# RWKV stage of a two-layer network: the division moved to GpSimd, the tanh kept in PSUM, TensorE's and ScalarE's order shifted

## The chip, the cores and the metric

The kernel runs on one core of one Trainium2 chip. The metric is the device time of one execution in microseconds (us), lower is better. A core has TensorE (matrix products, PE in the profile), VectorE (DVE), ScalarE (ACT), GpSimd (POOL) and SyncE (SP, which only issues transfers here). Each engine takes its instructions strictly in the order in which they are written; engines meet through semaphores that one counts up and another waits for. TensorE's clock is granted at one of two levels, 1.2 or 2.4 GHz, and the profile shows which.

## The reference, cut to what matters

Four sub-layers follow each other, each with a residual and a layer norm: attention with 16 heads, a mixture of 8 routed and 2 shared experts, an RWKV time-mixing layer, and a second mixture of experts. The change is in the third, which works on 4 batches of 512 tokens with 128 features, and on 1024 channels:

```python
R = _time_interp(x, EPS_R) @ Wr.T + br        # K and V likewise
W = -relu(time_decay) * t_rem
e = exp(clip(W + K, -20, 10))
eu = exp(clip(U + K, -20, 10))
A = shift(cumsum(e * V)) + eu * V
B = shift(cumsum(e)) + eu
out = (sigmoid(R) * (A / B)) @ Wo.T + bo
```

The running sums go over the tokens. The sigmoid is made from a tanh, as 0.5 (1 + tanh(R/2)), and the division by B as a product with exp(-ln B).

## The kernel before, in words

The four sub-layers stand one after the other, each with its own program per engine. The RWKV stage keeps channels on the 128 partitions and tokens along the free dimension. Its 1024 channels are 8 tiles of 128, times 4 batches: 32 tiles, numbered n = 0 to 31, each 128x512 numbers in 32 bit. There is no planner: the order on each engine is the order of its code.

For a tile n, in the order of the data:

- TensorE (`project`): the key K (L1111), the receptance R (L1116), the value V (L1121) with its bias (L1122), and the decay, which is added onto K in the same PSUM bank (L1125). K has two banks, V two, R one.
- ScalarE (`tile`): exp of K plus U (eu, L1203) between K and the decay; tanh of R into SBUF (L1207, four buffers); exp of K with the decay (ew, L1210).
- VectorE (`sums`): clips both exponentials at once (L1284), the running sum of ew (L1288), both products with V (L1293), the running sum of the first (L1296). One tile later it multiplies the numerator with 1 + tanh (`gate_sum`, L1304), six tiles later it divides (`divide`, L1311).
- GpSimd: adds up the numerator (`add_num`, L1050) and the denominator (`add_den`, L1057). `add_num` of tile n-1 also waits until VectorE has clipped tile n.
- ScalarE, once for four tiles, after tile 5, 9, 13, ... 29: the logarithm of four denominators at once (`logs`, L1215) and exp of its negative (`invert`, L1220). Logarithm and exp need different function tables, so each is led by a table load.
- TensorE (`output`, L1134): eight tiles later, 4 products of the divided tile with Wo.

Between these tiles lies the work of the batches, placed by numbers such as `RESIDUAL_AT` (after which tile a step comes): the interpolation of the next batch on VectorE (L1278), the residual and norm of a batch that is done (L1318, L1328), its routing logits on TensorE (L1148), the choice of two experts on VectorE (`top_two`, L1338 ff.), the places of its tokens (`find_slots`, L1363 ff.), and 8 scattering transfers on GpSimd (L1073). After the tile loop the last batch goes through the same steps, and then the last sub-layer begins.

Names in the profile: `sc` is the PSUM tensor whose six banks hold K, V, R and a bank of ones; `lent` holds weights; `num` and `den` numerator and denominator; `tail` the sum of the output products.

Of the kernel before, what the change touches and what calls it, by code (L numbers as in the profile page):

```python
# [21 lines left out]
ALU = mybir.AluOpType  # L22
# [3 lines left out]
P = 128  # L26
# [57 lines left out]
EDEEP, TH_DEEP, LAG = 3, 4, 6  # L84
# [19 lines left out]
def network(nc, a, out):  # L104

    top = ExitStack()
    with top:
# [109 lines left out]
        xn_turned, now_kept = sem("xn_turned"), sem("now_kept")  # L217
# [766 lines left out]
        with ExitStack() as three:  # L984
# [11 lines left out]
            th = [sb(f"th{u}", [P, S], ctx=three) for u in range(TH_DEEP)]  # L996
# [7 lines left out]
            kb_, vb_, rb_, ones = (bank[0], bank[1]), (bank[2], bank[3]), bank[4], bank[5]  # L1004
# [10 lines left out]
            MIX_AT, SCALE_AT = 4 - CT, 3 - CT  # L1015
            RESIDUAL_AT, APPLY_AT, TURN_AT, KEEP_AT = 14, 15, 17, 18
# [25 lines left out]
            def _(pool):  # L1042
# [39 lines left out]
                for n in range(NTILE):  # L1082
                    b = batch_at(n, APPLY_AT)
                    if b is not None:
                        norm_on_pool(pool, 3, b)
                    if n:
                        add_num(n - 1)
                    add_den(n)
                    for i in range(2 * TB):
                        b = batch_at(n, SCATTER_AT + i // 2)  # L1090
                        if b is not None:
                            scatter(b, i)
# [10 lines left out]
            def _(pe):  # L1103
                def project(n):
                    b, c, w = n // CT, n % CT, n % 2
                    cs = slice(c * P, (c + 1) * P)
# [4 lines left out]
                    pe.matmul(kb_[w], w_rwkv["k"][:, cs], mix[b % 2]["k"][:, :], start=True, stop=True).then_inc(k_ready, 1)  # L1111
                    if n:
                        pe.wait_ge(th_ready, n)
                    if c == 0:
                        pe.wait_ge(mixed, 3 * b + 2)
                    pe.matmul(rb_, w_rwkv["r"][:, cs], mix[b % 2]["r"][:, :], start=True, stop=True).then_inc(r_ready, 1)  # L1116
                    if n >= 2:
                        pe.wait_ge(prod_ready, n - 1)
                    if c == 0:
                        pe.wait_ge(mixed, 3 * b + 3)  # L1120
                    pe.matmul(vb_[w], w_rwkv["v"][:, cs], mix[b % 2]["v"][:, :], start=True, stop=False)  # L1121
                    pe.matmul(vb_[w], lead[:, cs], times[:, 1, :], start=False, stop=True).then_inc(v_ready, 1)  # L1122

                    pe.wait_ge(eu_ready, n + 1)
                    pe.matmul(kb_[w], lead[:, cs], times[:, 0, :], start=False, stop=True, skip_group_check=True)\  # L1125
                        .then_inc(kw_ready, 1)

                def output(n):
                    b, c = n // CT, n % CT
                    if c == 0:  # L1130
                        pe.wait_ge(tail_read[3], b)
                    pe.wait_ge(y_ready, n + 1)
# [31 lines left out]
                for n in range(NTILE):  # L1164
                    project(n)
                    if n >= CT:
                        output(n - CT)
                    for at, what in ((TURN_AT, turn_norm), (LOGITS_AT, logits), (COUNTS_AT, counts)):
                        b = batch_at(n, at)
                        if b is not None:  # L1170
                            what(b)
                b = B - 2
# [14 lines left out]
            def _(act):  # L1187
                act.wait_ge(setup, 2)

                def scale(b):  # L1190
# [3 lines left out]
                    for q in "krv":  # L1194
                        nc.scalar.mul(scaled[q][:, :], x_pad[:, b, 2:S + 2], 1.0 - MIX[q]).then_inc(scaled_ready, 1)

                def tile(n):
# [6 lines left out]
                    act.wait_ge(r_ready, n + 1)  # L1204
                    if n >= TH_DEEP:
                        act.wait_ge(gated_ready, n - TH_DEEP + 1)
                    nc.scalar.activation(th[n % TH_DEEP][:, :], rb_, ACT.Tanh, bias=brh[:, c:c + 1], scale=0.5)\  # L1207
                        .then_inc(th_ready, 1)
                    act.wait_ge(kw_ready, n + 1)
                    nc.scalar.activation(e_wu[n % EDEEP][:, 0, :], kb_[w], ACT.Exp, bias=col("bk", c)).then_inc(ew_ready, 1)  # L1210

# [32 lines left out]
                for n in range(NTILE):  # L1244
# [12 lines left out]
                    if b is not None:  # L1257
                        copy_rows(b)
                        weigh(b)
                last = NTILE // HALF - 1  # L1260
# [10 lines left out]
            def _(dve):  # L1271
                def interpolate(b):

                    if b >= 2:
                        dve.wait_ge(v_ready, (b - 1) * CT)
                    for k, q in enumerate("krv"):
# [4 lines left out]
                def sums(n):  # L1281
# [9 lines left out]
                    if n >= 2:  # L1291
                        dve.wait_ge(num_ready, n - 1)
                    nc.vector.tensor_tensor(prods[w][:, :, :], e[:, :, :], vb_[w].unsqueeze(1).to_broadcast([P, 2, S]),  # L1293
                                            ALU.mult).then_inc(prod_ready, 1)
                    dve.wait_ge(prod_ready, n + 1)
# [3 lines left out]
                def gate_sum(n):  # L1299
# [4 lines left out]
                    nc.vector.scalar_tensor_tensor(num[:, c, :], th[n % TH_DEEP][:, :], 1.0, num[:, c, :], ALU.add, ALU.mult)\  # L1304
                        .then_inc(gated_ready, 1)

                def divide(n):
# [3 lines left out]
                    nc.vector.tensor_tensor(num[:, c, :], num[:, c, :], den[:, c, :], ALU.mult).then_inc(y_ready, 1)  # L1311
# [90 lines left out]
                for n in range(NTILE):  # L1402
                    sums(n)
                    if n:
                        gate_sum(n - 1)
                    if n >= LAG:
                        divide(n - LAG)
# [386 lines left out]
```

## Time and profile before

| | us |
|---|---|
| median of 3 runs | 669.66 |
| lowest and highest run | 667.57 and 670.19 |
| the profiled execution, its own time | 670.72 |
| its span, first to last instruction | 668.9 |
| granted TensorE clock over the span | 0.874 |
| busy: PE, DVE, ACT, POOL | 481.5, 447.0, 280.4, 217.2 |

The RWKV stage begins at about 262 us, its tile loop runs from 272.5 to 468 us on VectorE, and the last sub-layer starts its transfers at 513 us. The averages of the whole span say little about this stage: TensorE is at its busiest in the last sub-layer, VectorE here. In the rows of the trace the first number is the start in us from the span's start, the second the duration in us; a bracket at the end tells how long the engine was idle before, and whom it waited for. Instructions of one engine overlap a little, so the pitch from start to start is what a step costs on a busy engine, not its duration.

### The profile page before, as it was taken

The page shows a single profiled execution, that of the slowest core. Times are in us where ns is not written, and L with a number is a line of the kernel's source. Part 1 is how long each engine was busy: PE and PEld are TensorE (multiplying, and loading weights), DVE is VectorE, ACT ScalarE, POOL GpSimd, SP SyncE. Part 2 cuts the span into 40 slices and gives each one's busy share as a digit, 9 for nine tenths or more (in the row PEclk, how much of TensorE's full clock was granted, in tenths as well). Part 3 has the DMA queues.
Part 4 walks back from the last instruction along what each step waited for, and adds up shares of the span by engine and source line. Part 5 has one row for each costly group of instructions (what it writes and reads, how often), then busy time and mean ns, then how long its engine had stood idle before and what let it go on. Part 6 is the DMA issues. An engine that isn't in the chain of part 4 may idle for free. (4 is left out here: it accounts for less than half of the span.)

```text
span 668.9 us, 10067 instructions
## 1 busy us (share of the span) xinstructions
PE 481.5 (72%) x2851; PEld 311.1 (47%) x2861; DVE 447.0 (67%) x1154; ACT 280.4 (42%) x359; POOL 217.2 (32%) x203
## 2 busy tenths in 40 slices
PE   6788778884859984868776867773720699999920
PEld 3333434342435553323342433432720699999910
DVE  2757787674586653699999999999450244444448
ACT  2677776672311222666676665562210122222200
POOL 1620020102171111344443448448433033333321
PEclk9869999798779997899989989986555799999975
DMA  5697443000500001400000000000004577777552
GB/s 191 177 234 186 113 121 87 1 1 0 205 0 0 1 1 39 124 1 0 0 1 0 1 4 20 9 3 26 25 21 127 161 230 233 233 233 234 161 138 63
DMA packets 38728, 57.05 MB, mean 85 GB/s; under 512 B 6780, under 2 KB 27260, under 8 KB 38676
## 3 DMA queue, kind: packets, MB, share of 16 engines
q1 hardware_dynamic: 36388, 51.87, 26.9%
q0 software_dynamic: 2304, 4.74, 2.1%
q8 instruction: 17, 0.28, 0.2%
q14 instruction: 19, 0.16, 0.1%
HBM read 46.09 MB, written 11.56 MB: 86 GB/s over the span
## 5 line engine op out<-in xcount | busy, mean ns | idle before, releaser
L1576 PE MATMUL sc<-xe,w_now 128*128 128x128 f32 x640 | 80.8, 280 | 1.1 <-DVE xe L1627 1.1
L1576 PEld LDWEIGHTS sc<-xe,w_now 128*128 128x128 f32 x640 | 76.2, 195 | 2.0 <-DVE xe L1627 1.8
L1627 DVE TENSOR_SCALAR xe<-tail,dom 128x128 f32<-128x128 f32 x40 | 14.0, 351 | 86.6 <-PE tail L1566 86.6
L1549 POOL DMA_INDIRECT y_rows<-y_out,place x40 | 38.2, 956 | 94.4 <-DVE y_out L1646 94.1
L279 POOL TENSOR_TENSOR rstd<-var_e,m_half 128x4 f32<-128x4 f32 x12 | 13.7, 1138 | 169.9 <-DVE var_e L261 169.9
L1050 POOL TENSOR_TENSOR num<-sum_ev,prods 128x512 f32<-128x512 f32 x32 | 40.6, 1269 | 80.6 <-issue 30.5
L1610 ACT ACTIVATE sil<-sc 128x512 f32<-128x512 f32 x40 | 23.9, 597 | 99.1 <-PE sc L1576 99.1
L1134 PE MATMUL tail<-lent,num 128*128 128x128 f32 x256 | 42.6, 323 | 25.1 <-DVE num L1311 17.0
L1134 PEld LDWEIGHTS tail<-lent,num 128*128 128x128 f32 x256 | 38.5, 230 | 34.0 <-DVE num L1311 23.0
L474 PE MATMUL sc<-q_st,k_st 72*128 72x512 bf16 (+3 forms) x256 | 48.4, 324 | 5.7 <-DMA k_st<-k_split 4.6
L1121 PE MATMUL sc<-mix_v,lent 128*128 128x512 f32 x64 | 36.5, 653 | 13.4 <-DVE prods L1293 12.8
L565 ACT ACTIVATE lent<-sc 128x1280 f32<-128x1280 f32 x32 | 38.0, 1244 | 16.0 <-PE sc L474 16.0
L1057 POOL TENSOR_TENSOR den<-sum_e,e_wu 128x512 f32<-128x512 f32 x32 | 40.7, 1272 | 8.6 <-DVE sum_e L1288 8.6
L1585 PE MATMUL sc<-w_all,hid 128*128 x320 | 42.4, 275 | 0.0
L1073 POOL DMA_INDIRECT x_sorted<-x_row,slot x32 | 33.6, 1050 | 24.7 <-DVE slot L1378 14.9
L565 ACT ACTIVATE probs<-sc 128x1280 f32<-128x1280 f32 x32 | 38.0, 1245 | 7.2 <-PE sc L474 7.1
L1111 PE MATMUL sc<-mix_k,lent 128*128 128x512 f32 x64 | 36.8, 659 | 4.6 <-DMA thr<-in_thr 4.6
L1288 DVE TENSOR_TENSOR_SCAN sum_e<-sc,e_wu 128x511 f32<-128x511 f32 x32 | 39.1, 1221 | 1.1
L1296 DVE TENSOR_TENSOR_SCAN sum_ev<-sc,prods 128x511 f32<-128x511 f32 x32 | 39.1, 1221 | 1.1
L474 PEld LDWEIGHTS sc<-q_st,k_st 72*128 72x128 bf16 x256 | 23.3, 103 | 35.0 <-issue 18.3
L1585 PEld LDWEIGHTS sc<-w_all,hid 128*128 128x128 f32 x320 | 38.9, 192 | 0.2 <-issue 0.2
L1293 DVE TENSOR_TENSOR prods<-e_wu,sc 128x1024 f32<-128x1024 f32 x32 | 38.2, 1195 | 0.0
(228 smaller groups left out, 1004.9 us busy)
## 6 DMA issues: line engine op xcount, KB each, us to landing
w_now<-in_w SPq DMA_DIRECT2D x40, 512.0 KB, 4.3
k_st<-k_split SPq DMA_DIRECT2D x32, 96.0 KB
x_in<-x_sorted SPq DMA_DIRECT2D x40, 64.5 KB, 2.9
q_st<-q_split SPq DMA_DIRECT2D x16, 144.0 KB
w_all<-in_w SPq DMA_DIRECT2D x8, 256.0 KB, 5.3
y_got<-y_rows SPq DMA_DIRECT2D x8, 256.0 KB, 5.1
q_split<-part SPq DMA_DIRECT2D x4, 384.0 KB, 4.2
k_split<-part SPq DMA_DIRECT2D x4, 384.0 KB, 5.0
```

The costliest lines, as they stand in the source:

```text
L474: ins = pe.matmul(sc[m % 2][:, KB_AT[kb]:KB_AT[kb] + KB_LEN[kb]], k_st[b % 2][:, h, AT_OF[kb] * P:(AT_OF[kb] + 1) * P], q_st[b % 2][:, h, ...
L565: nc.scalar.activation(probs[m % RING_P][:, :], sc[m % 2][:, 0:SC], ACT.Exp, scale=QK_SCALE)\
L1050: nc.gpsimd.tensor_tensor(num[:, n % CT, :], sum_ev[n % 2][:, :], prods[n % 2][:, 1, :], ALU.add)\
L1057: nc.gpsimd.tensor_tensor(den[:, n % CT, :], sum_e[n % 2][:, :], e_wu[n % EDEEP][:, 1, :], ALU.add)\
L1111: pe.matmul(kb_[w], w_rwkv["k"][:, cs], mix[b % 2]["k"][:, :], start=True, stop=True).then_inc(k_ready, 1)
L1134: ins = pe.matmul(tail[:, t * P:(t + 1) * P], num[:, c, t * P:(t + 1) * P], w_half[:, c, :], start=(c == 0 and t == 0), stop=(c == CT - 1) ...
L1288: nc.vector.tensor_tensor_scan(sum_e[w][:, 1:S], ones[:, 0:S - 1], e[:, 0, 0:S - 1], 0.0, ALU.mult, ALU.add).then_inc(sum_e_ready, 1)
L1293: nc.vector.tensor_tensor(prods[w][:, :, :], e[:, :, :], vb_[w].unsqueeze(1).to_broadcast([P, 2, S]), ALU.mult).then_inc(prod_ready, 1)
L1296: nc.vector.tensor_tensor_scan(sum_ev[w][:, 1:S], ones[:, 0:S - 1], prods[w][:, 0, 0:S - 1], 0.0, ALU.mult, ALU.add).then_inc(sum_ev_ready, 1)
L1549: nc.gpsimd.indirect_dma_start(out=y_rows[:, :], out_offset=bass.IndirectOffsetOnAxis(ap=place[w][:, 0:1], axis=0), in_=y_out[w][:, :], in ...
L1576: ins = pe.matmul(to[:, f * P:(f + 1) * P], w_now[j][:, lo + f * P:lo + (f + 1) * P], xe[w][:, :], start=True, stop=True)
L1585: ins = pe.matmul(down[w][:, 0:D], hid[w][:, f * P:(f + 1) * P], w2_all[:, bass.ds(e, 1), f * D:(f + 1) * D].rearrange("p o n -> p (o n)") ...
```

## The change

- VectorE no longer divides tiles 0 to 25: GpSimd does, right after `add_den`. The last six tiles stay on VectorE and count on a semaphore of their own, `y_last`.
- The tanh is written back into the PSUM bank that it is read from. R gets two banks for that, and V, which had two, keeps one.
- TensorE's order: V and R are made one step later than K and the decay of a tile.
- ScalarE takes eu, ew of a tile n and then the tanh of tile n-1; `logs` stays behind tiles 5, 9, ..., and `invert` moves one tile further back.
- VectorE's `gate_sum` of tile n-1 stands before the second running sum of tile n, not behind it.
- The scattering transfers of batch 0 go out one per tile instead of two. Interpolation and scaling take k, v, r in this order.

```diff
-    kb_, vb_, rb_, ones = (bank[0], bank[1]), (bank[2], bank[3]), bank[4], bank[5]
+    kb_, vb_, rb_, ones = (bank[0], bank[1]), bank[2], (bank[3], bank[4]), bank[5]
...
+    def scatter_now(n, i):
+        return next((b for b in range(2) if n == b * CT + SCATTER_AT + (i // 2 if b else i)), None)
...
+                def divide(n):                              # GpSimd
+                    c = n % CT
+                    pool.wait_ge(gated_ready, n + 1)
+                    pool.wait_ge(inv_ready, n // HALF + 1)
+                    pool.wait_ge(num_ready, n + 1)
+                    nc.gpsimd.tensor_tensor(num[:, c, :], num[:, c, :], den[:, c, :], ALU.mult).then_inc(y_ready, 1)
...
                     add_den(n)
+                    if n >= LAG:
+                        divide(n - LAG)
...
                 for n in range(NTILE):                      # TensorE
-                    project(n)
+                    key(n)
+                    if n:
+                        value(n - 1)
+                    decay(n)
                     if n >= CT:
                         output(n - CT)
+                    if n:
+                        receptance(n - 1)
...
+                def value(n):
+                    pe.wait_ge(prod_ready, n)
...
+                def receptance(n):
+                    if n >= 2:
+                        pe.wait_ge(gated_ready, n - 1)
...
                     act.wait_ge(kw_ready, n + 1)            # ScalarE, tile(n)
                     nc.scalar.activation(e_wu[n % EDEEP][:, 0, :], kb_[w], ACT.Exp, bias=col("bk", c)).then_inc(ew_ready, 1)
+                    if n:
+                        open_gate(n - 1)
+                def open_gate(n):
+                    act.wait_ge(r_ready, n + 1)
+                    nc.scalar.activation(rb_[n % 2], rb_[n % 2], ACT.Tanh, bias=brh[:, n % CT:n % CT + 1], scale=0.5)\
...
                     if n % HALF == 1 and n > HALF:
-                        k = n // HALF - 1
-                        logs(k)
-                        invert(k)
+                        logs(n // HALF - 1)
+                    if n % HALF == 2 and n > HALF:
+                        invert(n // HALF - 1)
...
+                    if n:                                   # VectorE, sums(n), after the products
+                        gate_sum(n - 1)
...
                     sums(n)
-                    if n:
-                        gate_sum(n - 1)
-                    if n >= LAG:
-                        divide(n - LAG)
```

TensorE, two tiles of the loop before: K, R, V with its bias, decay, output. In brackets is what each waits for.

```order
L1111 MATMUL sc0<-mix_k1,lent 128x512 [waits ew_ready]
L1116 MATMUL sc1<-mix_r1,lent 128x512 [waits th_ready]
L1121 MATMUL sc1<-mix_v1,lent 128x512 [waits prod_ready]
L1122 MATMUL sc1<-times,lead 128x512
L1125 MATMUL sc0<-times,lead 128x512 [waits eu_ready]
L1134 MATMUL tail<-lent,num 128x128 [waits y_ready]
```

The same place now: K of tile n, V of tile n-1, the decay of n, output of n-8, R of n-1, then K of n+1 and V of n.

```order
L1125 MATMUL sc0<-mix_k1,lent 128x512 [waits ew_ready]
L1141 MATMUL sc0<-mix_v1,lent 128x512 [waits prod_ready]
L1142 MATMUL sc0<-times,lead 128x512
L1132 MATMUL sc0<-times,lead 128x512 [waits eu_ready]
L1162 MATMUL tail<-lent,num 128x128 [waits y_ready]
L1162 MATMUL tail<-lent,num 128x128 x3
L1150 MATMUL sc1<-mix_r1,lent 128x512 [waits gated_ready]
L1125 MATMUL sc0<-mix_k1,lent 128x512 [waits ew_ready]
L1141 MATMUL sc0<-mix_v1,lent 128x512 [waits prod_ready]
```

What moved: V of a tile stood ahead of the decay of the same tile, and now stands behind that decay, the output, R of the tile before and K of the next.

ScalarE, around tile 9 and 10 before: logarithm and inversion of four denominators in a row, then eu, tanh and ew of tile 10.

```order
L1215 ACT_TABLE_LOAD
L1215 ACTIVATE den<-den 128x2048 [waits den_ready]
L1220 ACT_TABLE_LOAD
L1220 ACTIVATE den<-den 128x2048 [waits ln_ready]
L1203 ACTIVATE e_wu1<-sc0,ubk 128x512 [waits den_ready,prod_ready,k_ready]
L1207 ACTIVATE th2<-sc1,brh 128x512 [waits gated_ready,r_ready]
L1210 ACTIVATE e_wu1<-sc0,cols 128x512 [waits kw_ready]
```

The same place now, up to eu of tile 11:

```order
L1252 ACT_TABLE_LOAD
L1252 ACTIVATE den<-den 128x2048 [waits den_ready]
L1238 ACT_TABLE_LOAD [waits den_ready,prod_ready]
L1238 ACTIVATE e_wu1<-sc0,ubk 128x512 [waits k_ready]
L1240 ACTIVATE e_wu1<-sc0,cols 128x512 [waits kw_ready]
L1246 ACTIVATE sc1<-sc1,brh 128x512 [waits r_ready]
L1257 ACTIVATE den<-den 128x2048 [waits ln_ready]
L1238 ACTIVATE e_wu2<-sc0,ubk 128x512 [waits den_ready,prod_ready,k_ready]
```

What moved: the second table load now leads eu of tile 10, and the inversion (L1257) comes behind all of tile 10 and before eu of tile 11. There are still two table loads for four tiles.

## Rows read from the trace of the kernel before

**Rows 1.** Busy us in a stretch: PE, PEld, DVE, ACT, POOL; clock, DMA share, GB/s.

```profile
275.00:455.00 180.00, 132.02 (x456) 64.49 (x462) 176.94 (x273) 114.68 (x139) 90.09 (x78) 0.96 0.01 4
```

**Rows 2.** Timeline of VectorE, one tile.

```profile
326.10 1.20 DVE L1293 TENSOR_TENSOR prods<-e_wu,sc 128x1024 f32<-128x1024 f32 x1
327.33 1.22 DVE L1296 TENSOR_TENSOR_SCAN sum_ev<-sc,prods 128x511 f32<-128x511 f32 x1
328.47 0.67 DVE L1304 SCALAR_TENSOR_TENSOR num<-th,num 128x512 f32<-128x512 f32 x1
329.05 0.68 DVE L1311 TENSOR_TENSOR num<-num,den 128x512 f32<-128x512 f32 x1
329.65 0.69 DVE L1284 TENSOR_SCALAR e_wu<-e_wu 128x1024 f32<-128x1024 f32 x1
330.37 1.22 DVE L1288 TENSOR_TENSOR_SCAN sum_e<-sc,e_wu 128x511 f32<-128x511 f32 x1
```

**Rows 3.** Timeline of GpSimd, same tile.

```profile
330.47 1.26 POOL L1050 TENSOR_TENSOR num<-sum_ev,prods 128x512 f32<-128x512 f32 x1 [2.91 <-DVE num L1311]
331.70 1.27 POOL L1057 TENSOR_TENSOR den<-sum_e,e_wu 128x512 f32<-128x512 f32 x1
```

**Rows 4.** Timeline of TensorE, one tile at the full clock.

```profile
320.48 0.39 PE L1125 MATMUL sc<-times,lead 128*128 128x512 bf16 x1 [2.61 <-ACT e_wu L1203]
320.70 1.05 PE L1134 MATMUL tail<-lent,num 128*128 128x128 f32 x8
321.59 1.02 PE L1111 MATMUL sc<-mix_k,lent 128*128 128x512 f32 x2
322.45 1.02 PE L1116 MATMUL sc<-mix_r,lent 128*128 128x512 f32 x2
323.31 1.02 PE L1121 MATMUL sc<-mix_v,lent 128*128 128x512 f32 x2
324.39 0.38 PE L1125 MATMUL sc<-times,lead 128*128 128x512 bf16 x1
```

**Rows 5.** Timeline of ScalarE: one tanh, then logarithm and inversion.

```profile
323.51 0.69 ACT L1207 ACTIVATE th<-sc,brh 128x512 f32<-128x512 f32 x1 [0.17 <-PE sc L1116]
...
335.06 1.28 ACT L1215 ACT_TABLE_LOAD   x1
336.36 1.91 ACT L1215 ACTIVATE den<-den 128x2048 f32<-128x2048 f32 x1
...
339.58 1.91 ACT L1220 ACTIVATE den<-den 128x2048 f32<-128x2048 f32 x1
341.40 0.67 ACT L1203 ACTIVATE e_wu<-sc,ubk 128x512 f32<-128x512 f32 x1
```

**Rows 6.** Timeline of TensorE after that wait, at the lower clock.

```profile
342.12 0.39 PE L1125 MATMUL sc<-times,lead 128*128 128x512 bf16 x1 [2.61 <-ACT e_wu L1203]
...
343.43 1.91 PE L1111 MATMUL sc<-mix_k,lent 128*128 128x512 f32 x2
...
346.64 1.02 PE L1121 MATMUL sc<-mix_v,lent 128*128 128x512 f32 x2
```

**Rows 7.** Timeline: GpSimd and VectorE, a collision.

```profile
403.09 1.28 POOL L1057 TENSOR_TENSOR den<-sum_e,e_wu 128x512 f32<-128x512 f32 x1
403.99 0.93 DVE L1304 SCALAR_TENSOR_TENSOR num<-th,num 128x512 f32<-128x512 f32 x1
```

**Rows 8.** Timeline: routing logits and their first reader.

```profile
426.18 0.96 PE L1148 MATMUL pv<-g_w,x_now 128*128 128x8 f32 x8
430.46 0.18 DVE L1338 COPY lg<-pv 128x32 f32<-128x32 f32 x1
```

**Rows 9.** Groups of instructions by line, 250 to 440 us: a scattering transfer.

```profile
L1073 POOL DMA_INDIRECT x_sorted<-x_row,slot x8 | 8.8, 1094 | 2.7 <-issue 1.6 <-POOL x_row L1068 1.0
```

**Rows 10.** Timeline: the first tile.

```profile
267.70 0.69 ACT L1203 ACTIVATE e_wu<-sc,ubk 128x512 f32<-128x512 f32 x1 [1.59 <-PE sc L1111]
274.40 1.20 DVE L1293 TENSOR_TENSOR prods<-e_wu,sc 128x1024 f32<-128x1024 f32 x1
```

More of the change, by code:

```diff
@@ L83 @@
 RING_P, SHARED_P = 8, 4
-EDEEP, TH_DEEP, LAG = 3, 4, 6
+EDEEP, LAG = 3, 6
 class Steps:
@@ L216, in network @@
         ln_ready, inv_ready, y_ready, put_done = sem("ln_ready"), sem("inv_ready"), sem("y_ready"), sem("put_done")
-        xn_turned, now_kept = sem("xn_turned"), sem("now_kept")
+        xn_turned, now_kept, y_last = sem("xn_turned"), sem("now_kept"), sem("y_last")
         xe_ready = sem("xe_ready")
@@ L995, in network @@
             sum_ev = [sb(f"sum_ev{u}", [P, S], ctx=three) for u in range(2)]
-            th = [sb(f"th{u}", [P, S], ctx=three) for u in range(TH_DEEP)]
+            ON_POOL = NTILE - LAG
             num = sb("num", [P, CT, S], ctx=three)
@@ L1088, in _ @@
                     add_den(n)
+                    if n >= LAG:
+                        divide(n - LAG)
                     for i in range(2 * TB):
-                        b = batch_at(n, SCATTER_AT + i // 2)
+                        b = scatter_now(n, i)
                         if b is not None:
@@ L1103, in _, with key @@
             def _(pe):
-                def project(n):
+                def key(n):
                     b, c, w = n // CT, n % CT, n % 2
-                    cs = slice(c * P, (c + 1) * P)
                     if n >= 2:
@@ L1110, in project, with decay @@
                         pe.wait_ge(mixed, 3 * b + 1)
-                    pe.matmul(kb_[w], w_rwkv["k"][:, cs], mix[b % 2]["k"][:, :], start=True, stop=True).then_inc(k_ready, 1)
-                    if n:
-                        pe.wait_ge(th_ready, n)
+                    pe.matmul(kb_[w], w_rwkv["k"][:, c * P:(c + 1) * P], mix[b % 2]["k"][:, :], start=True, stop=True)\
+                        .then_inc(k_ready, 1)
+                def decay(n):
+                    c, w = n % CT, n % 2
+                    pe.wait_ge(eu_ready, n + 1)
+                    pe.matmul(kb_[w], lead[:, c * P:(c + 1) * P], times[:, 0, :], start=False, stop=True, skip_group_check=True)\
+                        .then_inc(kw_ready, 1)
+                def value(n):
+                    b, c = n // CT, n % CT
+                    cs = slice(c * P, (c + 1) * P)
+                    pe.wait_ge(prod_ready, n)
                     if c == 0:
                         pe.wait_ge(mixed, 3 * b + 2)
-                    pe.matmul(rb_, w_rwkv["r"][:, cs], mix[b % 2]["r"][:, :], start=True, stop=True).then_inc(r_ready, 1)
+                    pe.matmul(vb_, w_rwkv["v"][:, cs], mix[b % 2]["v"][:, :], start=True, stop=False)
+                    pe.matmul(vb_, lead[:, cs], times[:, 1, :], start=False, stop=True).then_inc(v_ready, 1)
+                def receptance(n):
+                    b, c, w = n // CT, n % CT, n % 2
                     if n >= 2:
-                        pe.wait_ge(prod_ready, n - 1)
+                        pe.wait_ge(gated_ready, n - 1)
                     if c == 0:
                         pe.wait_ge(mixed, 3 * b + 3)
[L1121 to L1126, printed above, removed]
+                    pe.matmul(rb_[w], w_rwkv["r"][:, c * P:(c + 1) * P], mix[b % 2]["r"][:, :], start=True, stop=True)\
+                        .then_inc(r_ready, 1)
                 def output(n):
@@ L1131, in output @@
                         pe.wait_ge(tail_read[3], b)
-                    pe.wait_ge(y_ready, n + 1)
+                    if n < ON_POOL:
+                        pe.wait_ge(y_ready, n + 1)
+                    else:
+                        pe.wait_ge(y_last, n - ON_POOL + 1)
                     for t in range(TB):
@@ L1171, in _ @@
                             what(b)
+                value(NTILE - 1)
+                receptance(NTILE - 1)
                 b = B - 2
@@ L1193, in scale @@
                         act.wait_ge(mixed, 3 * b)
-                    for q in "krv":
+                    for q in "kvr":
                         nc.scalar.mul(scaled[q][:, :], x_pad[:, b, 2:S + 2], 1.0 - MIX[q]).then_inc(scaled_ready, 1)
@@ L1259, in _ @@
                         weigh(b)
+                open_gate(NTILE - 1)
                 last = NTILE // HALF - 1
@@ L1274, in interpolate @@
                     if b >= 2:
+                        dve.wait_ge(r_ready, (b - 1) * CT)
                         dve.wait_ge(v_ready, (b - 1) * CT)
-                    for k, q in enumerate("krv"):
+                    for k, q in enumerate("kvr"):
                         dve.wait_ge(scaled_ready, 3 * b + k + 1)
@@ L1303, in gate_sum @@
                     dve.wait_ge(th_ready, n + 1)
-                    nc.vector.scalar_tensor_tensor(num[:, c, :], th[n % TH_DEEP][:, :], 1.0, num[:, c, :], ALU.add, ALU.mult)\
+                    nc.vector.scalar_tensor_tensor(num[:, c, :], rb_[n % 2], 1.0, num[:, c, :], ALU.add, ALU.mult)\
                         .then_inc(gated_ready, 1)
@@ L1310, in divide @@
                     dve.wait_ge(inv_ready, n // HALF + 1)
[L1311 removed]
+                    nc.vector.tensor_tensor(num[:, c, :], num[:, c, :], den[:, c, :], ALU.mult).then_inc(y_last, 1)
                 norms = [Steps(dve, step[3], b * NORM_STEPS, NORM_STEPS) for b in range(B)]
```

9 lines of the change are left out of this document (2 added, 7 removed).

## The prediction

> **What bounds the kernel now.** I read the busy times by stretch first. From 275 to 455 us, nearly the whole tile loop, VectorE is busy 176.9 of 180 us, TensorE 132.0, ScalarE 114.7, GpSimd 90.1 [rows 1]: here VectorE is the bound. Then its timeline: a tile is six instructions without a gap, and the pitches from start to start are 1.23 (products), 1.14 (running sum), 0.58 (gate), 0.60 (divide), 0.72 (clip) and 1.14 (running sum, as the other one), together 5.41 us [rows 2]. GpSimd does two additions for a tile at a pitch of 1.23 and then waits 2.91 [rows 3]. TensorE needs 0.22 for the decay, 0.89 for the output, 0.86 each for K and R and 1.08 for V, 3.91 a tile [rows 4]. ScalarE is blocked for four tiles' logarithm and inversion from 335.06 to 341.40, 6.34 us [rows 5], and TensorE's decay waits for it, 2.61 us idle [rows 4, 6]. That costs nothing before, since the V that VectorE needs next stands ahead of this decay, and exponentials lie ready.
>
> **The change part by part.**
>
> *VectorE.* It loses the divide in 26 tiles: 26 x 0.60 = 15.6 us. The second running sum had to wait for the products (pitch 1.23 at a duration of 1.20); with the gate between them the products cost their duration less the overlap of 0.08 that the running sum shows (1.22 against 1.14), so some 1.11: 31 x 0.12 = 3.7 us. New pitch 4.69 a tile. The gate now reads PSUM. No row shows that; the products, which also read PSUM, take 1.17 ns per element, the gate from SBUF 1.30 [rows 2], so I take no difference and keep 0.1 a tile, 3 us, to either side.
>
> *The first tile.* Its decay no longer stands behind R and V. ScalarE has eu at 267.70 [rows 10], so the decay goes out 0.73 later, at 268.4; then K of tile 1 and V of tile 0 at the lower clock (K takes about 1.7 there [rows 6]) end at 272 to 272.7, and the first products, now at 274.40 [rows 10], start 1.5 to 2.1 earlier. I take 2.0.
>
> *GpSimd.* 26 products are new. No row shows a GpSimd product of this shape: from below it is bounded by VectorE's divide, 0.68 [rows 2], from above by two of the additions, 2.5; I take the addition, 1.27 at a pitch of 1.23, the same engine and shape. In one tile, counted from the start of VectorE's clip, the numerator starts at 0.82 (330.47 less 329.65 [rows 2, 3]), the denominator at 2.05, the divide at 3.28, and it ends at 4.55, while VectorE's next clip is due at 4.69. It fits by 0.14. Queued behind the divide are the next numerator and, in tiles 21 to 31, the transfers; VectorE's gate waits for the numerator, 0.9 after it is there.
>
> A collision of the two engines is in the trace: a gate that started at 403.99, while GpSimd's addition ran to 404.37, took 0.93 instead of 0.67 [rows 7], 0.26 more. After the change the gate has only one operand in SBUF, so the clip, the interpolation and the norm remain exposed. The Trainium skill ("GPSIMD Engine Reference", section 8, Key points) says that GpSimd shares its SBUF interfaces with VectorE and contends with VectorE instructions in a two-port mode or with two SBUF inputs. By that rule, with which the row agrees, a divide that comes late holds up the next clip; by the timeline it comes in time. That is the second rival.
>
> A transfer costs GpSimd 1.09 and a gap of 0.3 [rows 9]. Tile 21 has three operations (3.7), small additions and the first transfer, some 3 more: VectorE then waits about 1.2 for the numerator. Tiles 29 and 30 have 3.7 + 2 x 1.3 = 6.3 against 4.69, less what the gate's 0.9 covers: 2.1. The norm's small operation on GpSimd in tiles 15, 23 and 31 costs about 0.5 each. Together 4.8.
>
> *TensorE and ScalarE.* Here a new wait comes in. V of a tile now stands behind its decay, the output, R of the tile before and K of the next. Count from the tanh that precedes a logarithm, for the tile n = 9, 13, ...: table load 0.70, logarithm 2.00 (0.70 + 1.30), table load 3.93, eu of n+1 at 5.22 [rows 5], decay 0.73 later (342.12 less 341.40 [rows 5, 6]) at 5.95, R 7.06, K 7.92, V 8.78, and with its 1.08 and 0.2 to the next engine the products of n+1 at 10.06. V may only start when the products two tiles earlier are done, as its bank is single, so the tanh comes some 4.7 after the products of n-2 started (1.25, V 1.08, decay 0.22, output 0.25 later for the divide and 0.89 long, then 1.06 from R to tanh, 322.45 to 323.51 [rows 4, 5]). The products of n+1 are due 3 x 4.69 = 14.07 after those and come at 14.76: 0.7 late. The inversion follows the tanh of n (8.12), at 8.70; eu of n+2 at 10.52, decay 11.25, V 14.08, products 15.36: 5.30 after the ones before, 0.6 late. A whole round of this chain takes 21.24 for four tiles, against 18.76 by VectorE alone and 4 x 5.41 = 21.64 before.
>
> VectorE's batch work gives cover: interpolation (3 x 0.60, after tiles 4, 12, 20), residual, expert choice and places (about 2 each) make up for the waits near tiles 5, 21 and 29, and nearly for those of 13 and 17. There remain tile 9 (1.3) and tile 13 (0.1). But the expert choice after tiles 18 and 26 reads logits which TensorE makes at the end of its step 19 or 27. Before they were there 3.3 us ahead (426.18 + 0.96 against 430.46 [rows 8]). Now the chain is: inversion at 8.70, two copies, eu at 11.7, decay 12.4, output, R 13.5, logits 14.4 to 15.4, while VectorE is ready 2.83 after the products (1.11 + 0.58 + 1.14), at 13.0: 2.4 late, and 2.0 for the other batch. Sum 5.8.
>
> *The clock.* After one wait of 2.61 TensorE ran on at the full clock, after another of 2.61 at 1.2 GHz: from the decay to V it took 4.52 (342.12 to 346.64) instead of 2.83 (320.48 to 323.31) [rows 4, 6], 1.69 more. Until now that was hidden behind VectorE. TensorE's wait grows: V ends 1.74 after the tanh, the decay follows at 5.95, so 4.2 idle. I take the low clock behind 7 of 10 such waits. It counts where there is no cover, near tiles 9, 13, 17 and 25: 4 x 0.7 x 1.69 = 4.7, with 0 and 6.8 as ends.
>
> *Sum.* 15.6 + 3.7 + 2.0 - 4.8 - 5.8 - 4.7 = 6.0 us less. The end of the loop and the last sub-layer keep their work and only start earlier. The profiled execution took 670.72, of which 668.9 are its span; the median of the runs is 669.66, so from there 663.7.
>
> **The rivals.**
>
> *VectorE stays the bound* and the waits for V and the logits are hidden: 21.3 - 4.8 = 16.5 less, 653.2. For it: ScalarE runs well ahead of VectorE in the rows of before. Against it: the single bank of V, which ties TensorE to the products.
>
> *GpSimd takes the gain*: a divide just 0.4 longer than an addition, or three waits ahead of it, uses up the 0.14, and then each clip waits as the gate in [rows 7] did: 26 x 0.26 = 6.8 eats the 6.0, 670.5. For it: the thin margin; against it: a delayed clip also delays GpSimd's next tile, so the two tend to settle on a common rhythm.
>
> *Slower: the clock stays low.* If the second wait of a round (for the inversion) keeps TensorE at 1.2 GHz, a further tile of 3.91 takes twice as long: 1.69 + 3.9 = 5.6 at each of the four uncovered places, 22.4 instead of 4.7, and 669.66 - 10.7 + 22.4 = 681.4. It turns slower from 2.7 us a place on (10.7 / 4). For it: waits of 4.2 and then about 1.5 in each round; against it: in the rows the clock is back after three matrix products. The Trainium skill ("TensorE: Matmul & The Clock Gate", section "HAM oscillation") warns of just this, a TensorE that waits between bursts and starts each burst at the low clock. By that rule every one of these waits is followed by the low clock; the trace has it after one of the two waits shown.
>
> **How the numbers follow.** Forecast 0.60, VectorE alone 0.10, GpSimd 0.20, low clock 0.10. The forecast's own range is 657 to 668: 3 us for the gate, the ends of the clock, and a share of the waits. The range of 655 to 671 adds most of the GpSimd case and leaves out about 2 in 10. A measurement can tell about 0.5% (3.3 us) from no change: below 666.3 lie the first rival, nine tenths of the forecast and a little of the second rival, 0.66; within, 0.21; slower, 0.13.
>
> **What would show it.** Right: products 4.69 apart in tiles 1 to 9; late products behind tiles 9 and 13 with VectorE waiting for V; VectorE idle about 2 us before the copy of the logits; TensorE idle about 4 us before the decay behind each logarithm, some of them followed by K of 1.9. GpSimd's divides of 1.27, ending just before the clip. Wrong: no idle time on VectorE (first rival); clips of 0.9 and more, or divides well over 1.3 (second); K at 1.9 through whole tiles (third).

## The result and the profile after

The changed kernel takes 676.08 us (median of five runs, 671.04 to 679.30) against 670.19 of the kernel before, run beside it: a ratio of 1.0078, 95% interval 1.0048 to 1.0107. It is slower by 5.9 us, where 663.7 was forecast and 671 was the upper end. One of the five runs of the kernel before took 2182.16 and is not in the ratio; without it the median is 669.93. The profiled execution took 679.3, the slowest of the five; its span is 677.3.

Positions in the loop compare best from VectorE's products of tile 0 to those of tile 31: 185.70 us before (274.40 to 460.10), 195.05 after (274.12 to 469.17). Up to tile 26 the changed kernel is ahead, 150.93 against 152.51; from there to tile 31 it takes 44.12 against 33.19. The first tile is shorter, as the timeline of the kernel after shows against [rows 10]: from ScalarE's first exponential to the first products it is 4.57, not 6.70.

```profile
269.55 0.69 ACT L1238 ACTIVATE e_wu<-sc,ubk 128x512 f32<-128x512 f32 x1 [1.34 <-PE sc L1125]
...
274.12 1.22 DVE L1332 TENSOR_TENSOR prods<-e_wu,sc 128x1024 f32<-128x1024 f32 x1 [0.45 <-PE sc L1142]
```

Busy time in the stretch of [rows 1], kernel after:

```profile
275.00:455.00 180.00, 129.39 (x431) 66.40 (x436) 157.04 (x244) 108.11 (x133) 116.71 (x99) 0.89 0.02 6
```

VectorE's timeline after, one tile and the next products, against [rows 2]:

```profile
283.04 1.20 DVE L1332 TENSOR_TENSOR prods<-e_wu,sc 128x1024 f32<-128x1024 f32 x1
284.15 0.68 DVE L1345 SCALAR_TENSOR_TENSOR num<-sc,num 128x512 f32<-128x512 f32 x1
284.75 1.21 DVE L1337 TENSOR_TENSOR_SCAN sum_ev<-sc,prods 128x511 f32<-128x511 f32 x1
285.88 0.67 DVE L1323 TENSOR_SCALAR e_wu<-e_wu 128x1024 f32<-128x1024 f32 x1
286.58 1.22 DVE L1327 TENSOR_TENSOR_SCAN sum_e<-sc,e_wu 128x511 f32<-128x511 f32 x1
287.72 1.20 DVE L1332 TENSOR_TENSOR prods<-e_wu,sc 128x1024 f32<-128x1024 f32 x1
```

Groups by line after, in the same stretch (busy us, mean ns of one, idle before):

```profile
L1332 DVE TENSOR_TENSOR prods<-e_wu,sc 128x1024 f32<-128x1024 f32 x30 | 36.0, 1201 | 13.5 <-PE sc L1142 6.8 <-remote 6.6
L1071 POOL TENSOR_TENSOR num<-num,den 128x512 f32<-128x512 f32 x24 | 30.5, 1269 | 4.5 <-issue 4.5
L1323 DVE TENSOR_SCALAR e_wu<-e_wu 128x1024 f32<-128x1024 f32 x29 | 20.2, 696 | 1.7 <-ACT e_wu L1240 1.7
L1345 DVE SCALAR_TENSOR_TENSOR num<-sc,num 128x512 f32<-128x512 f32 x29 | 19.8, 684 | 0.6 <-POOL num L1055 0.6
```

The pitch of a tile is 4.68, the divide on GpSimd takes 1.27 and the clip on average no longer than before (0.696 against 0.693; one clip, at 421.36, takes 1.18). But VectorE, busy 176.9 of 180 us before, is busy 157.0: it now waits 13.5 us for V, 0.45 of it before the first tile. TensorE's granted clock falls from 0.96 to 0.89. One of these waits, at tile 10, in the timeline after (ScalarE's tanh, logarithm and exponential, TensorE's decay, output, R, K and V, VectorE's products):

```profile
313.06 0.66 ACT L1246 ACTIVATE sc<-sc,brh 128x512 f32<-128x512 f32 x1 [1.27 <-PE sc L1150]
...
315.04 1.91 ACT L1252 ACTIVATE den<-den 128x2048 f32<-128x2048 f32 x1
...
318.26 0.69 ACT L1238 ACTIVATE e_wu<-sc,ubk 128x512 f32<-128x512 f32 x1
319.00 0.61 PE L1132 MATMUL sc<-times,lead 128*128 128x512 bf16 x1 [3.47 <-ACT e_wu L1238]
319.40 1.92 PE L1162 MATMUL tail<-lent,num 128*128 128x128 f32 x8
321.11 1.92 PE L1150 MATMUL sc<-mix_r,lent 128*128 128x512 f32 x2
322.82 1.86 PE L1125 MATMUL sc<-mix_k,lent 128*128 128x512 f32 x2
324.51 1.02 PE L1141 MATMUL sc<-mix_v,lent 128*128 128x512 f32 x2
325.79 1.22 DVE L1332 TENSOR_TENSOR prods<-e_wu,sc 128x1024 f32<-128x1024 f32 x1 [3.40 <-remote]
```

TensorE stands idle for 3.47 before the decay, which waits for the exponential behind the logarithm. Then output, R and K run at the lower clock, 1.9 instead of 1.0: from decay to V it is 5.51, against 2.83 in [rows 4] and 4.52 in [rows 6]. (The products' releaser, "remote", is V: its second matrix product has no record here.)

The loss is in tiles 28 to 30. In the timeline after: GpSimd's last transfer of batch 0, then ScalarE's copy of the rows of batch 1, the exponential behind it, TensorE's decays and VectorE's products of tiles 29 and 30:

```profile
441.26 1.01 POOL L1086 DMA_INDIRECT x_sorted<-x_row,slot  x1 [0.17 <-issue]
443.72 1.14 ACT L1277 COPY x_row<-x_tok 128x512 f32<-128x512 f32 x2 [9.36 <-DMA x_sorted<-x_row,slot]
444.87 0.67 ACT L1238 ACTIVATE e_wu<-sc,ubk 128x512 f32<-128x512 f32 x1
445.59 0.61 PE L1132 MATMUL sc<-times,lead 128*128 128x512 bf16 x1 [9.48 <-ACT e_wu L1238]
...
452.23 1.22 DVE L1332 TENSOR_TENSOR prods<-e_wu,sc 128x1024 f32<-128x1024 f32 x1 [3.32 <-PE sc L1142]
455.59 0.61 PE L1132 MATMUL sc<-times,lead 128*128 128x512 bf16 x1 [3.40 <-ACT e_wu L1238]
462.35 1.22 DVE L1332 TENSOR_TENSOR prods<-e_wu,sc 128x1024 f32<-128x1024 f32 x1 [3.44 <-remote]
```

The copy overwrites the rows that the transfers of batch 0 read, so it has to wait until the eighth is done. In the kernel before, with the eighth in tile 24, the same copy starts at 430.87 without a wait. With one transfer a tile that one goes out only in tile 28, and ScalarE, which had come to this copy 9.36 us earlier, waits with the exponential of tile 29 queued behind it. The logarithm follows directly, so a second wait comes right after.

### The profile page after: what moved, and what is told of

The parts are those of the page before. It is cut to its first block and busy times, and to the rows that moved or that the text cites. A ratio compares the mean times of both kernels' runs of the same rounds, so it can differ in the third digit from the quotient of the medians.

```text
span 677.3 us, 10040 instructions
## 1 busy us (share of the span) xinstructions
PE 487.8 (72%) x2851; PEld 316.9 (47%) x2861; DVE 428.5 (63%) x1128; ACT 280.5 (41%) x359; POOL 249.4 (37%) x229
## 5 line engine op out<-in xcount | busy, mean ns | idle before, releaser
L1613 PE MATMUL sc<-xe,w_now 128*128 128x128 f32 x640 | 82.4, 284 | 1.1 <-DVE xe L1664 1.1
L1613 PEld LDWEIGHTS sc<-xe,w_now 128*128 128x128 f32 x640 | 77.8, 199 | 1.9 <-DVE xe L1664 1.8
L1162 PEld LDWEIGHTS tail<-lent,num 128*128 128x128 f32 x256 | 41.5, 238 | 13.2 <-POOL num L1071 7.8
L1125 PE MATMUL sc<-mix_k,lent 128*128 128x512 f32 x64 | 39.5, 706 | 5.6 <-DMA thr<-in_thr 4.4
L1132 PE MATMUL sc<-times,lead 128*128 128x512 bf16 x31 | 13.3, 428 | 41.7 <-ACT e_wu L1238 41.5
L1141 PE MATMUL sc<-mix_v,lent 128*128 128x512 f32 x64 | 34.5, 620 | 8.6 <-DVE prods L1332 8.5
```

What stands on the lines that cost most here:

```text
L1125: pe.matmul(kb_[w], w_rwkv["k"][:, c * P:(c + 1) * P], mix[b % 2]["k"][:, :], start=True, stop=True)\
L1141: pe.matmul(vb_, w_rwkv["v"][:, cs], mix[b % 2]["v"][:, :], start=True, stop=False)
L1613: ins = pe.matmul(to[:, f * P:(f + 1) * P], w_now[j][:, lo + f * P:lo + (f + 1) * P], xe[w][:, :], start=True, stop=True)
```

## The experiments

Theory 1: that copy costs most of the loss, and the low clock behind the logarithm more than I had priced. Rival A: the new order with V in a single bank costs the time, the transfer is a symptom. Rival B: GpSimd's divides take back what VectorE saves. The last column is the distance from the products of tile 0 to those of tile 31 in the one profiled execution, whose time can lie some us off the median (r1: 664.64 against 670.34).

| kernel | us | ratio to before, 95% | loop |
|---|---|---|---|
| before / changed | 670.19 / 676.08 | 1.0078 (1.0048 to 1.0107) | 185.70 / 195.05 |
| r1_pairs | 670.34 | 1.0010 (0.9990 to 1.0031) | 186.73 |
| r2_before_spread | 674.98 | 1.0075 (1.0048 to 1.0101) | 189.67 |
| r3_pairs_busy | 663.82 | 0.9916 (0.9887 to 0.9945) | 181.78 |
| r4_logs_inside | 660.66 | 0.9867 (0.9836 to 0.9899) | 180.24 |
| r5_copy_later | 667.43 | 0.9958 (0.9936 to 0.9980) | 185.57 |
| r6_divide_vector | 670.04 | 0.9997 (0.9977 to 1.0016) | 188.53 |
| r7_logits_early | 657.26 | 0.9801 (0.9770 to 0.9832) | 174.62 |
| r8_all | 653.69 | 0.9754 (0.9720 to 0.9787) | 171.65 |
| r9_all_divide_vector | 663.70 | 0.9905 (0.9885 to 0.9925) | 182.03 |
| r10_two_banks | 694.73 | 1.0358 (1.0333 to 1.0383) | 210.86 |
| r11_before_divide_pool | 671.71 | 1.0013 (0.9998 to 1.0028) | 185.37 |
| r12_invert_behind | 673.54 | 1.0056 (1.0035 to 1.0078) | 190.61 |

**The copy's wait: r1, r2, r5.** In r1 the changed kernel's transfers go in pairs again; in r2 the kernel before has them one a tile; in r5 the changed kernel copies batch 1's rows a tile later.

```diff
 # r1 (r2 does the opposite to the kernel before)
-return next((b for b in range(2) if n == b * CT + SCATTER_AT + (i // 2 if b else i)), None)
+return batch_at(n, SCATTER_AT + i // 2)
 # r5, ScalarE's loop over tiles
-    copy_rows(b)
+    if b == 0:
+        copy_rows(b)
     weigh(b)
+if n == CT + WEIGH_AT + 1:
+    copy_rows(1)
```

> The changed kernel, with the scattering transfers of batch 0 in pairs again (tiles 21 to 24). My theory: in the changed kernel ScalarE's copy of the rows of batch 1 waited 9.36 us for the eighth transfer, which GpSimd sends only in tile 28; with pairs that wait is gone, and what followed it (decay of tile 29 9.48 us late, products 3.3 us late twice). GpSimd has 6.3 us of work a tile in tiles 21 to 24 and costs up to 3 us more there. So 9 to 11 us less than the changed kernel, 665 to 668. Rival A, the order of V and its single bank cost the time and the transfer is only a symptom: the copy waits for something else, 674 to 678. Rival B, divides on GpSimd collide with VectorE: four tiles with two transfers each are worse than eight with one, 679.

> The kernel before, with nothing changed but that batch 0's scattering transfers go out one a tile (tiles 21 to 28). My theory: ScalarE's copy of batch 1's rows waits for the eighth transfer here too, some 8 to 9 us on ScalarE; the kernel before has exponentials ready and V ahead of the decay, so half of it is covered, and it costs about 4.5 us: 674. Rivals A and B (the order of V, the divides): the spread by itself costs nothing, 670.

> The changed kernel, its transfers one a tile as they are, but ScalarE's copy of the rows of batch 1 stands behind tile 29 and its logarithm instead of behind tile 28. If it is ScalarE's queue behind that wait that costs the time (my theory), the exponentials of tile 29 go out in time and the eighth transfer has landed before the copy is reached: about 8 us less than the changed kernel, some 668, without the 3 us that the pairs cost GpSimd in r1_pairs. If the late transfer itself holds up the end of the loop (through the slots or the transfers of batch 1), it stays at 674 to 677.

r2 came out 4.9 us slower than before, r5 8.65 faster than the changed kernel, both as theory 1 had it; r1 gave only 5.7 by the medians (8.3 in the loop), for it pays on GpSimd. ScalarE's copy in the timeline of r2, and then in that of r5:

```profile
442.36 1.14 ACT L1244 COPY x_row<-x_tok 128x512 f32<-128x512 f32 x2 [12.70 <-DMA x_sorted<-x_row,slot]
```

```profile
441.85 1.14 ACT L1277 COPY x_row<-x_tok 128x512 f32<-128x512 f32 x2 [1.49 <-DMA x_sorted<-x_row,slot]
```

And in r1, VectorE's gates from tile 22 on, the first and the last of four that wait for a numerator behind two transfers a tile:

```profile
397.93 0.69 DVE L1345 SCALAR_TENSOR_TENSOR num<-sc,num 128x512 f32<-128x512 f32 x1 [1.60 <-POOL num L1055]
...
418.69 0.69 DVE L1345 SCALAR_TENSOR_TENSOR num<-sc,num 128x512 f32<-128x512 f32 x1 [1.12 <-POOL num L1055]
```

So the move of the transfers has two sides: on GpSimd it saves some 3.2 us (up to tile 26 the loop takes 150.91 in r5, 154.11 in r1), through ScalarE it costs 8.65 (r5), and alone in the kernel before it costs 4.9 (r2).

**The low clock and the logarithm: r3, r4, r12.** r3 fills TensorE's wait before the decay with four products that nobody reads; r4 takes the logarithm one step later, behind the first exponential; r12 puts the inversion back behind the logarithm. All have pairs, as r1.

```diff
 # r3, TensorE
     value(n - 1)
+if n % HALF == 2 and n > HALF:
+    keep_busy(n)    # 4 x matmul into the free bank of R, after gate n - 3
 decay(n)
 # r4, ScalarE's tile, and logs(...) taken out of tiles n % HALF == 1
 nc.scalar.activation(e_wu[n % EDEEP][:, 1, :], ...)
+if n % HALF == 2 and n > HALF:
+    logs(n // HALF - 1)
 act.wait_ge(kw_ready, n + 1)
 # r12, ScalarE
 logs(n // HALF - 1)
-if n % HALF == 2 and n > HALF:
-    invert(n // HALF - 1)
+    invert(n // HALF - 1)
```

> As r1_pairs, and TensorE runs four more matrix products, whose results nobody reads, before the decay of tiles 6, 10, 14, 18, 22, 26 and 30, where it waits for ScalarE's logarithm. If the low clock after these waits costs 2.7 us each at the four to six uncovered places, its output, receptance and K behind the decay take 0.9 us instead of 1.9, and the time is up to 8 us less than r1_pairs (about 659). If the low clock is covered by other work, no difference or slightly slower, since the idle products end after the wait in places.

> As r1_pairs, and ScalarE takes its logarithm one step later, between the two exponentials of a tile (behind the first, which releases the decay), so that TensorE's decay, and V behind it, don't stand behind the logarithm. If the waits for V and the low clock are what the order of V costs (my theory), most of them go: about 10 us less than r1_pairs, 655 to 658. If VectorE or GpSimd is the bound between the logarithms (rival B), or the wait only moves to the second exponential, no gain over r1_pairs, 665 to 668.

> As r1_pairs, but the inversion stands directly behind the logarithm again, in the same tile. My theory: ScalarE then holds back the next first exponential, the decay and V by the inversion as well, 1.9 us more at each of six places (tiles 10, 14, 18, 22, 26, 30): up to 11 us more than r1_pairs, 678 to 681. If the second wait of a round, for the inversion a tile later, costs as much as it saves: 670.

r3 is 6.5 us below r1 (5.0 in the loop). Its timeline at tile 10, the unread products (L1131) and what follows:

```profile
312.37 3.60 PE L1131 MATMUL sc<-mix_r,lent 128*128 128x512 f32 x8
316.01 0.39 PE L1137 MATMUL sc<-times,lead 128*128 128x512 bf16 x1
316.24 1.05 PE L1167 MATMUL tail<-lent,num 128*128 128x128 f32 x8
317.13 1.02 PE L1155 MATMUL sc<-mix_r,lent 128*128 128x512 f32 x2
...
318.85 1.02 PE L1146 MATMUL sc<-mix_v,lent 128*128 128x512 f32 x2
320.12 1.22 DVE L1339 TENSOR_TENSOR prods<-e_wu,sc 128x1024 f32<-128x1024 f32 x1 [0.73 <-PE sc L1147]
```

From decay to V it is 2.84 again, and the wait for V shrinks from 3.35 in r1 to 0.73: of such a wait 2.6 us are the low clock. r4 does better, 9.7 us below r1 (6.5 in the loop; 655 to 658 was expected), by taking the logarithm out of the way of V. At tile 10 VectorE waits for nothing; TensorE's wait comes one tile later, 2.63 behind the inversion of the denominators. 1.28 and 0.27 remain for VectorE at tiles 11 and 12, but the routing logits now come 4.00 late. r12 missed: 3.2 us slower than r1, not 8 to 11. VectorE waits longer at tile 10, before its clip and before its products, 4.77 together against 3.35 (timeline of r12):

```profile
322.48 0.69 DVE L1322 TENSOR_SCALAR e_wu<-e_wu 128x1024 f32<-128x1024 f32 x1 [1.62 <-ACT e_wu L1240]
...
327.58 1.22 DVE L1331 TENSOR_TENSOR prods<-e_wu,sc 128x1024 f32<-128x1024 f32 x1 [3.15 <-remote]
```

but its waits for the logits (1.83 and 1.50 in r1) are gone, since no inversion stands ahead of the exponential of the tile that makes them. Over the loop the waits for V and before the clips ahead of it are 17.3 against 9.0, so the theory was right there; the logits (3.3) and shorter waits for numerators (1.2) give back more than half. The shift of the inversion is worth 3 us here.

Rival A thus falls as an account of the loss, since r5 moves only the copy and r2 only the transfers. But it is right that the new order costs time: without these waits r4 and r7 are faster than the kernel before.

**The divides: r6, r9, r11.** r6 and r9 put them back on VectorE, in r1 and in r8; r11 moves them alone, in the kernel before.

```diff
 # r6, r9 (r11 the other way round); VectorE's loop
     sums(n)
+    if n >= LAG:
+        divide(n - LAG)
 # GpSimd's loop
     add_den(n)
-    if n >= LAG:
-        divide(n - LAG)
```

> As r1_pairs, but all divides on VectorE again; the new order of V, the single bank of V, tanh in PSUM and the later logarithms stay. My theory: 26 divides cost 15.6 us of VectorE's time, of which the shorter waits for V (about 1.2 at three places), the expert choice (1) and the numerators of tiles 22 to 25 (4.2) give back some 8: 677 or 678, 7 slower than r1_pairs. Rival B, divides on GpSimd cost VectorE as much as they save: 670 or less.

> As r8_all, with all divides on VectorE again. In r6_divide_vector, with the waits of the changed order in it, this cost nothing against r1_pairs (670.0 and 670.3), though I had expected 7: the waits became shorter by about as much as the divides added. My theory now: where VectorE hardly waits (r8_all waits 0.6 us for V and 0.6 for numerators), 25 divides in the loop at 0.60 cost their full 15 us, so 667 to 669. If something else bounds the loop even in r8_all (rival B, GpSimd), 654 to 658.

> The kernel before, with nothing changed but the 26 divides, which go to GpSimd at the place where the changed kernel has them; R, V, tanh, gate, logarithms and transfers (in pairs) stay. My theory: V stands ahead of the decay and has two banks, so VectorE stays the bound; 15.6 us less, of which GpSimd takes back 4.2 in tiles 22 to 25 and the logits some 2: 660. Rival B: the divides on GpSimd are worth nothing, as r6_divide_vector suggests, through collisions or the later numerators: 668 to 671.

r6 is as fast as r1, where I expected 7 more; r9 is 10 slower than r8, where I expected 15; r11 gains nothing, where I expected 660. First r1 and r6, groups of the same 170 us from the first products (busy us, mean ns, idle before):

```profile
L1332 DVE TENSOR_TENSOR prods<-e_wu,sc 128x1024 f32<-128x1024 f32 x29 | 34.8, 1201 | 9.0 <-PE sc L1142 8.8
L1345 DVE SCALAR_TENSOR_TENSOR num<-sc,num 128x512 f32<-128x512 f32 x28 | 19.2, 685 | 3.9 <-POOL num L1055 3.9
```

```profile
L1322 DVE TENSOR_TENSOR prods<-e_wu,sc 128x1024 f32<-128x1024 f32 x29 | 34.8, 1200 | 3.1 <-PE sc L1132 3.1
L1335 DVE SCALAR_TENSOR_TENSOR num<-sc,num 128x512 f32<-128x512 f32 x28 | 19.1, 683 | 0.4 <-POOL num L1055 0.4
L1342 DVE TENSOR_TENSOR num<-num,den 128x512 f32<-128x512 f32 x22 | 14.6, 665 | 0.0
```

The 14.6 us of divides stand in place of 9.4 us of waits (the loop of r6 is 1.8 longer, the medians are equal): with ScalarE's logarithm ahead of the decay, VectorE isn't the bound, and its saving turns into waiting. Where the waits are gone (r8), the divides are worth 10.4 us of loop, 9.8 of it up to tile 26; behind that r8 is held up 1.01 by the last transfer, whose slots it overwrites, and 1.96 by an exponential that stands behind ScalarE's copy. In r11 it is the gate that takes most of the gain. Its group by line over the 170 us (0.677 before):

```profile
L1317 DVE SCALAR_TENSOR_TENSOR num<-th,num 128x512 f32<-128x512 f32 x28 | 29.0, 1036 | 1.2 <-POOL num L1051 1.2
```

And one gate in the timeline of r11, beside two GpSimd instructions:

```profile
400.39 1.26 POOL L1058 TENSOR_TENSOR den<-sum_e,e_wu 128x512 f32<-128x512 f32 x1
400.48 2.95 DVE L1317 SCALAR_TENSOR_TENSOR num<-th,num 128x512 f32<-128x512 f32 x1 [1.23 <-POOL num L1051]
401.61 1.26 POOL L1066 TENSOR_TENSOR num<-num,den 128x512 f32<-128x512 f32 x1
```

The gate of before reads both operands from SBUF. It starts 0.09 after GpSimd's sum and ends at 403.43, 0.56 after the divide, through which it stood too. Up to tile 22, with gates of mostly 0.87, r11 is still 5.4 us ahead of the kernel before; it loses 4.2 in tiles 22 to 25 and 2.6 in tile 30, where the transfers go in pairs and the gates take up to 2.95. So rival B holds for the kernel before with its transfers in pairs; one transfer a tile was not tried there. And tanh in PSUM is what lets the divide go to GpSimd: in the changed kernel 27 gates of the loop share at least 0.2 us with a GpSimd addition or product, and all take 0.68 or 0.69; in r11 the 26 that do take 0.85 to 2.95, and the other six 0.67 to 0.69.

**V in two banks: r10.** r5 with V in two banks and ahead of the decay; to free a bank the ones of the running sums go to SBUF.

```diff
-kb_, vb_, rb_, ones = (bank[0], bank[1]), bank[2], (bank[3], bank[4]), bank[5]
+kb_, vb_, rb_ = (bank[0], bank[1]), (bank[2], bank[5]), (bank[3], bank[4])
+ones = sb("ones", [P, S], ctx=three)
     key(n)
-    if n:
-        value(n - 1)
+    value(n)
     decay(n)
```

> As r5_copy_later, but V has two banks again and stands ahead of the tile's decay; the second bank is the one that held the ones for the running sums, which now lie in SBUF. VectorE waited 12.1 us for V in r5_copy_later (3.43, 3.27, 1.78, 1.27 and 2.35). If V behind the decay is their cause (my theory), at least 9 of these go and the time is 657 or 658; the waits for logits (1.7 each) stay. If the exponentials come as late as V did, VectorE waits before its clip instead, and the time stays at 665 to 668; running sums that read ones from SBUF and become longer would show in their duration (1.21 now).

27 us slower than r5, where I expected 10 less. Not one wait for V is left, but the ones in SBUF give the running sums two SBUF operands. VectorE and GpSimd in the timeline of r10:

```profile
318.93 1.22 DVE L1330 TENSOR_TENSOR_SCAN sum_e<-ones,e_wu 128x511 f32<-128x511 f32 x1
319.04 2.18 POOL L1056 TENSOR_TENSOR num<-sum_ev,prods 128x512 f32<-128x512 f32 x1 [0.70 <-DVE e_wu L1326]
321.18 1.28 POOL L1063 TENSOR_TENSOR den<-sum_e,e_wu 128x512 f32<-128x512 f32 x1
321.87 1.67 DVE L1340 TENSOR_TENSOR_SCAN sum_ev<-ones,prods 128x511 f32<-128x511 f32 x1
323.46 1.70 DVE L1326 TENSOR_SCALAR e_wu<-e_wu 128x1024 f32<-128x1024 f32 x1
```

A numerator takes 2.18 instead of 1.27, the second running sum 1.67 instead of 1.21, the clip 1.70 instead of 0.70, the pitch is 6.25. At that pitch a single bank might have left no wait for V either, so it is not shown that two banks remove it, nor what they would be worth: no bank was free without this price.

**Putting it together: r7, r8.** r7 is r4 with the logits a tile earlier; r8 adds the single transfers and r5's later copy.

```diff
 # r7 (r8 in addition: one transfer a tile, copy_rows(1) behind tile 29)
-RESIDUAL_AT, APPLY_AT, TURN_AT, KEEP_AT = 14, 15, 17, 18
+RESIDUAL_AT, APPLY_AT, TURN_AT, KEEP_AT = 14, 15, 17, 17
-CHOOSE_AT, LOGITS_AT, COUNTS_AT, ... = 18, 19, 20, ...
+CHOOSE_AT, LOGITS_AT, COUNTS_AT, ... = 18, 18, 20, ...
```

> As r4_logs_inside, and the copy of the normalized rows and the logits a tile earlier: ScalarE copies behind tile 17, TensorE makes the logits at the end of its step 18, and no longer behind the decay of tile 19, which waited 3.44 us for the exponential and left the clock low. VectorE waited 4.00 us for these logits in r4_logs_inside. If that wait is on the path, about 4 us less, 656 to 657; if the VectorE time is only filled by another wait (for V of tile 19, or GpSimd's numerator), no change, 660.

> As r7_logits_early, but with batch 0's transfers one a tile as in the changed kernel, and ScalarE's copy of batch 1 behind tile 29 as in r5_copy_later. VectorE waited 4.2 us for GpSimd's numerators in tiles 22 to 25 with pairs; that goes, and about 1 comes back in the tiles after: 3 us less than r7_logits_early, some 653. If the late last transfer matters beyond ScalarE's queue, it is as slow as r7_logits_early or slower.

Both came nearly as expected (656 to 657, and 653). r8, 653.7 us, is 2.5% faster than the kernel before, and close to the first rival of the prediction, VectorE alone as the bound (653.2), in part by chance: in its loop VectorE still waits 4.2. TensorE's timeline in r8, decay of tile 11 behind the inversion, and R at the full clock (in r4, after the same wait of 2.63, output and R took 1.92 and 1.42):

```profile
321.42 0.39 PE L1132 MATMUL sc<-times,lead 128*128 128x512 bf16 x1 [2.63 <-ACT e_wu L1238]
...
322.53 1.02 PE L1150 MATMUL sc<-mix_r,lent 128*128 128x512 f32 x2
```

And the groups by line of VectorE's products and gates in r8, 170 us from the first products:

```profile
L1335 DVE TENSOR_TENSOR prods<-e_wu,sc 128x1024 f32<-128x1024 f32 x31 | 37.1, 1197 | 0.6 <-PE sc L1142 0.6
L1348 DVE SCALAR_TENSOR_TENSOR num<-sc,num 128x512 f32<-128x512 f32 x30 | 20.5, 683 | 0.6 <-POOL num L1055 0.6
```

## Why the prediction was wrong

The step that failed is that on GpSimd. It priced the transfers by GpSimd's time ("A transfer costs GpSimd 1.09 and a gap of 0.3 ... Together 4.8"), put the wait for the eighth to land at nothing, and didn't ask who waits for it. The notice was in the code: ScalarE's copy of the next batch's rows waits for all eight, and the edit moves the eighth from tile 24 to tile 28, directly ahead of that copy. Measured, this is 8.65 us (r5 against the changed kernel) of the 12.4 between forecast and result, and it turns the sign.

- *VectorE's own time* was right: pitch 4.69 forecast, 4.68 measured, and the gate from PSUM costs nothing (0.684 against 0.677).
- *The first tile*: 2.0 forecast, 2.1 measured (6.70 less 4.57).
- *GpSimd's own time*: 4.8 forecast, about 1.1 seen up to tile 30 (0.63 of waiting for a numerator and 0.5 at the clip of 421.36). For tiles 29 and 30 its own terms give 2.3, not 2.1.
- *The wait for V*: right in place and cause, too small in size. The sum had 6.1 for it (1.3, 0.1, and 4.7 for the clock); up to tile 26 VectorE waited 3.40, 3.24, 1.77 and 1.26, together 9.67 (products of tiles 10, 14, 18 and 26). The mis-sized term is the clock: 7 chances in 10 of 1.69 a place, from [rows 6], where K starts 1.31 after the decay. It was low at all four places. At tiles 18 and 26 it cost the 1.69 (decay to V 4.52); at tiles 10 and 14 the output takes 1.92 too, and from decay to V it is 5.51 and 5.34, 2.7 and 2.5 more than at the full clock. Together 8.6 against 4.7; r3 confirms the 2.7 of tile 10 with 2.6. (The 21.24 of a whole round doesn't follow from its steps, 18.76 + 0.7 + 0.6 = 20.06; nothing in the sum uses it.)
- *The logits*: 4.4 forecast, 1.78 and 1.70 measured, as VectorE's first copy of them shows (the second is at 429.70):

```profile
378.66 0.19 DVE L1379 COPY lg<-pv 128x32 f32<-128x32 f32 x1 [1.78 <-PE pv L1176]
```

- *What is left*: the 3.6 by which the wait for V was too small is about what lies between r5 (667.4) and the forecast (663.7), in part by chance. r5 waits another 2.35 for V at tile 30 and 0.99 on VectorE for the eighth transfer; the logits and GpSimd's own time, in turn, cost less than forecast.
- *GpSimd as the bound* (second rival): not in the changed kernel; divides fit, and of 29 clips one is held up. r11 shows why: the mechanism is real, but the change moves the gate out of its way.
- *Clock stays low* (third rival): no whole tile ran at the lower clock; K after V takes 1.02 again. Slower was right for another reason. The Trainium skill ("TensorE: Matmul & The Clock Gate", section "HAM oscillation") says of a kernel whose TensorE waits between bursts that each burst starts at the low clock: the rows of tile 10 agree, and r3, which fills that wait, has its output at 1.05 instead of 1.92. After the 2.63 of r8 the clock was full.

## What to carry to other kernels

When a transfer is issued later, follow its landing to every engine that waits for it, and look at what is queued in order behind that waiting instruction; its cost on the issuing engine is the small part. Taking work off the busiest engine pays only as far as no other chain is close behind: here 15 us of divides were worth 0 (r1 against r6) or 10 (r8 against r9), depending on where the logarithm, the logits, the transfers and the copy stood. A wait of TensorE can cost itself and slow products behind it, here up to 2.7 us, so put the instruction that releases TensorE ahead of the long one.

## What the runs showed of the hardware

A VectorE instruction with two SBUF operands and a GpSimd instruction don't share the time, one waits for the other to end: in r10 the numerator ends 1.07 after the running sum that had started 0.11 before it (321.22 and 320.15), and the second running sum ends 1.08 after the denominator sum (323.54 and 322.46). The clip, with one operand in SBUF, is held up too: 1.70 in r10, where the divide runs on into it, and 1.18 once in the changed kernel. With one operand in PSUM the gate runs beside GpSimd undisturbed (0.684). The Trainium skill ("GPSIMD Engine Reference", section 8, Key points) names the contention and the two SBUF inputs; these rows agree. A late starter waits out the whole instruction, or two of them (the gate of 2.95); the gate of [rows 7] ends 0.55 after the addition, that of 2.95 ends 0.56 after the divide.
